# A Mamba-2 mixer slot: z formed right behind y, y kept in PSUM, squares in a tile of their own, gate half tiles paired in some slots

### Which function is being tuned?

```python
h = layernorm(x)                                   # x: 1024 tokens x 512
proj = h @ in_proj_w.T                             # gate 8192 | x, B, C 10240 | dt 128
hBC = silu(causal_conv4(proj[xBC]) + conv_b)       # per channel, 4 taps
x, B, C = split(hBC)                               # 128 heads x 64, 8 groups x 128 each
dt = softplus(proj[dt] + dt_bias); A_dt = -exp(A_log) * dt
# chunks of 128 tokens, per head:
L = exp(segment_sum(A_dt)); M = (C B^T) * L
y_diag = M @ (x * dt)
state  = decay * state + (B * decay)^T @ (x * dt)  # carried from chunk to chunk
y_off  = (C @ state) * exp(cumsum(A_dt))
y = y_diag + y_off + D * x
y = y * rsqrt(mean(y**2) + eps) * norm_w * silu(gate)
x = x + layernorm(y @ out_proj_w.T)
x = x + layernorm(ffn_int8(layernorm(x)))          # gated FFN, 1376 wide
```

### What does the change do?

- z of a slot is formed in that slot, right behind y, on VectorE; only its low part is left in the next slot.
- y is kept in PSUM: the state's share is scaled in its bank, the skip addition reads that bank and writes y in SBUF, the last addition writes into the bank of the diagonal product, and gating and squaring read it there. Only the first sum stays in SBUF.
- The squares go to a tile `ysq` (the place that `xskip` had); the next y no longer waits for GpSimd's sum. The diagonal product now waits for z and for the squares of the chunk before. GpSimd masks the next decays ahead of the sum of squares.
- The eight gate parts of a half step run as 1, 0, 2, 1, 0, 2, 0, 2 over its slots: two in the slots without a unit. The second of two goes to the bank of the output projection.
- The products of B and C, with the transposes of B, run for up to two chunks at a time, in the slots with one gate part or none, and are copied to SBUF together; those of a group's first chunk run at the end of the slot ahead.

The diff (one line of context; waits of the last stage and the first call of the copies are left out):

```diff
@@ -62 @@
 UNIT_SLOTS = [0, 1, 3, 4, 6]
+GATE_SLOTS = ((0,), (), (1, 2), (3,), (), (4, 5), (), (6, 7))
+SECOND_PARTS = (2, 5, 7)
+GROUP_CHUNKS = ((1,), (2, 3), (), (4,), (5, 6), (), (7,), ())
 COL_TILES = (slice(0, 64), slice(64, 128))
@@ -166 @@
         xdec = t("xdec", [128, HC])
-        xskip = t("xskip", [128, HC])
+        ysq = t("ysq", [128, HC])
         state = t("state", [128, HC])
@@ -177 @@
-        raws = [unit_raw[:, :, :], xskip[:, :].rearrange("p (k n) -> p k n", k=KT)]
+        raws = [unit_raw[:, :, :], ysq[:, :].rearrange("p (k n) -> p k n", k=KT)]
         xin = acc
@@ -266 @@
+        def slot_parts(hs, c):
+            return [p for p in (NCH * hs + XT + k for k in GATE_SLOTS[c]) if p < PARTS]
+        def parts_through(hs, c):
+            return min(PARTS, NCH * hs + XT + sum(len(GATE_SLOTS[i]) for i in range(c + 1)))
         def part_of(p):
@@ -278 @@
                 return psum[:, p % 2, :]
+            if p >= XT and (p - XT) % NCH in SECOND_PARTS:
+                return p_out
             return p_gate
@@ -441 @@
                 pool.wait_ge(sem["ysq"], m + 1)
-                pool.tensor_tensor(y[:, 0:256], y[:, 0:256], y[:, 256:512], ALU.add).then_inc(sem["sq_half"], 1)
+                pool.tensor_tensor(ysq[:, 0:256], ysq[:, 0:256], ysq[:, 256:512], ALU.add).then_inc(sem["sq_half"], 1)
                 pool.wait_ge(sem["sq_half"], m + 1)
                 if first_hs:
-                    pool.tensor_tensor(ssq[:, c, :], y[:, 0:128], y[:, 128:256], ALU.add).then_inc(sem["ssq"], 1)
+                    pool.tensor_tensor(ssq[:, c, :], ysq[:, 0:128], ysq[:, 128:256], ALU.add).then_inc(sem["ssq"], 1)
                     return
-                pool.tensor_tensor(y[:, 0:128], y[:, 0:128], y[:, 128:256], ALU.add).then_inc(sem["sq_tile"], 1)
+                pool.tensor_tensor(ysq[:, 0:128], ysq[:, 0:128], ysq[:, 128:256], ALU.add).then_inc(sem["sq_tile"], 1)
                 pool.wait_ge(sem["sq_tile"], m - NCH + 1)
-                pool.tensor_tensor(ssq[:, c, :], ssq[:, c, :], y[:, 0:128], ALU.add).then_inc(sem["ssq"], 1)
+                pool.tensor_tensor(ssq[:, c, :], ssq[:, c, :], ysq[:, 0:128], ALU.add).then_inc(sem["ssq"], 1)
@@ -549 @@
                                            per_head(tb[:, 2, c, :]), ALU.mult).then_inc(sem["xdt"], 1)
-                        if not start:
-                            square_sum(n - 1, (c - 1) % NCH, n <= NCH)
                         more = not (last and half)
@@ -555 @@
                             mask(n + 1, (c + 1) % 2, 8 * g + (8 * half + c + 1) // 2 + 1)
+                        if not start:
+                            square_sum(n - 1, (c - 1) % NCH, n <= NCH)
                         s = split_in(c, half, last)
@@ -638 @@
-            def tok_copies(n, g, half, c):
+            def tok_copies(n):
                 act.wait_ge(sem["xtr"], n + 1)
                 act.activation(xtok[:, :], p_tr, ACT.Copy).then_inc(sem["xtok"], 1)
-                if half == 0:
-                    act.wait_ge(sem["bg"], NCH * g + c + 1)
-                    act.activation(gb[:, c, :, :].rearrange("p a n -> p (a n)"), p_bg, ACT.Copy).then_inc(sem["gb"], 1)
+            def group_copies(g, chunks):
+                act.wait_ge(sem["bg"], NCH * g + chunks[-1] + 1)
+                act.activation(gb[:, chunks[0]:chunks[-1] + 1, :, :].rearrange("p c a n -> p (c a n)"),
+                               p_gate[:, 0:256 * len(chunks)], ACT.Copy).then_inc(sem["gb"], len(chunks))
@@ -668 @@
                 act.wait_ge(sem["z"], m + 1)
-                act.activation(y[:, :], y[:, :], ACT.Square).then_inc(sem["ysq"], 1)
+                if m > 0:
+                    act.wait_ge(sem["ssq"], m)
+                else:
+                    act.wait_ge(sem["unit_l"], PRE + 1)
+                act.activation(ysq[:, :], p_ydiag, ACT.Square).then_inc(sem["ysq"], 1)
@@ -775 @@
                             gate_tanh(3)
-                        if n + XT < PARTS:
-                            gate_tanh(n + XT)
+                        parts = slot_parts(hs, c)
+                        for p in parts:
+                            gate_tanh(p)
                         if 2 <= c < 2 + XT and more:
@@ -794 @@
                             act.wait_ge(sem["mmat"], n + 1)
-                            tok_copies(n + 1, g2, h2 % 2, (c + 1) % NCH)
+                            tok_copies(n + 1)
+                        next_group = half == 1 and c == NCH - 1 and not last
+                        if next_group or (half == 0 and GROUP_CHUNKS[c]):
+                            group_copies(g + half, (0,) if next_group else GROUP_CHUNKS[c])
                         if last and half == 1 and c >= 3:
@@ -820 @@
-            def add_skip(src, par, hs, c):
+            def add_skip(dst, src, par, hs, c):
                 for i in range(XT):
                     ic = slice(i * CHUNK, (i + 1) * CHUNK)
-                    mm = dve.scalar_tensor_tensor(y[:, ic], xch[par][:, i, chunk_cols(c)], dskip[:, hs, i:i + 1],
+                    mm = dve.scalar_tensor_tensor(dst[:, ic], xch[par][:, i, chunk_cols(c)], dskip[:, hs, i:i + 1],
                                                   src[:, ic], ALU.mult, ALU.add)
@@ -827 @@
-            def finish_y(m, c, hs, start):
+            def finish_y(m, c, hs):
                 dve.wait_ge(sem["ydiag"], m + 1)
                 if c == 0:
-                    if not start:
-                        dve.wait_ge(sem["ssq"], m)
-                    add_skip(p_ydiag, hs % 2, hs, c).then_inc(sem["y"], 1)
+                    add_skip(p_ydiag, p_ydiag, hs % 2, hs, c).then_inc(sem["y"], 1)
                 else:
                     dve.wait_ge(sem["y_skip"], 7 * hs + c)
-                    dve.tensor_tensor(y[:, :], y[:, :], p_ydiag, ALU.add).then_inc(sem["y"], 1)
+                    dve.tensor_tensor(p_ydiag, y[:, :], p_ydiag, ALU.add).then_inc(sem["y"], 1)
@@ -842 @@
                     dve.wait_ge(sem["zl"], m)
-                dve.tensor_tensor(by_tile(z[:, :]), by_tile(y[:, :]), sgate[:, :, chunk_cols(c)], ALU.mult
+                dve.tensor_tensor(by_tile(z[:, :]), by_tile(p_ydiag), sgate[:, :, chunk_cols(c)], ALU.mult
                                   ).then_inc(sem["z"], 1)
@@ -995 @@
                         if not start:
-                            gated(n - 1, (c - 1) % NCH)
                             z_low(n - 1)
@@ -1007 @@
                             gate_silu(3)
-                        if n + XT < PARTS:
-                            gate_silu(n + XT)
+                        parts = slot_parts(hs, c)
+                        for p in parts:
+                            gate_silu(p)
                         if unit is not None:
@@ -1014 @@
                             dve.wait_ge(sem["decay_in"], 32 * (7 * hs + c))
-                            dve.wait_ge(sem["ssq"], n)
-                            dve.tensor_tensor(y[:, :], p_yoff, row_decay[:, :], ALU.mult).then_inc(sem["yoff_e"], 1)
+                            dve.tensor_tensor(p_yoff, p_yoff, row_decay[:, :], ALU.mult).then_inc(sem["yoff_e"], 1)
                         if c < NCH - 1:
@@ -1025 @@
                             dve.wait_ge(sem["yoff_e"], 7 * hs + c)
-                            add_skip(y[:, :], half, hs, c).then_inc(sem["y_skip"], 1)
+                            add_skip(y, p_yoff, half, hs, c).then_inc(sem["y_skip"], 1)
                         if 0 < c < NCH - 1:
@@ -1030 @@
                             dve.tensor_tensor(state[:, :], state[:, :], p_state, ALU.add).then_inc(sem["s_new"], 1)
-                        finish_y(n, c, hs, start)
+                        finish_y(n, c, hs)
+                        gated(n, c)
                         if unit is not None:
@@ -1045 @@
             groups(dve, group)
-            gated(SLOTS - 1, NCH - 1)
             z_low(SLOTS - 1)
@@ -1103 @@
-            def to_tokens(n, c, par, g):
+            def to_tokens(n, c, par):
                 sl = slice(c * CHUNK, (c + 1) * CHUNK)
@@ -1108 @@
                 mm.then_inc(sem["xtr"], 1)
-                if par == 0:
-                    if n > 0:
-                        pe.wait_ge(sem["gate_silu"], n + XT)
-                    pe.matmul(p_bg[:, 0:128], b_ch[:, sl], c_ch[g % 2][:, sl], start=True, stop=True)
-                    pe.transpose(p_bg[:, 128:256], b_ch[:, sl], ident[:, :]).then_inc(sem["bg"], 1)
+            def group_products(g, chunks, parts_before):
+                if parts_before:
+                    pe.wait_ge(sem["gate_silu"], parts_before)
+                if NCH * g + chunks[0] > 0:
+                    pe.wait_ge(sem["gb"], NCH * g + chunks[0])
+                for i, c in enumerate(chunks):
+                    sl = slice(c * CHUNK, (c + 1) * CHUNK)
+                    pe.matmul(p_gate[:, 256 * i:256 * i + 128], b_ch[:, sl], c_ch[g % 2][:, sl], start=True, stop=True)
```

(37 more changed lines are left out.)

### Where does the old version spend its time?

One profiled execution on the slowest core, in us unless ns is written; L12 is line 12 of the kernel. 1 busy time (PEld: TensorE's weight loads), 2 busy tenths in 40 slices (PEclk: granted clock), 3 DMA queues, 4 the chain that ended last, 5 costly groups with the idle time before them and its releaser, 6 DMA issues. The chain is left out here.

```text
span 1982.8 us, 28230 instructions
## 1 busy us (share of the span) xinstructions
PE 1818.3 (92%) x9732; PEld 1409.9 (71%) x9732; DVE 1629.2 (82%) x2088; ACT 987.3 (50%) x2103; POOL 1205.9 (61%) x1219
## 2 busy tenths in 40 slices
PE   6999999999999999999999999999999999768996
PEld 5777777777677777777777777777777776546885
DVE  7788888888888888888888878888888888775777
ACT  5655545554545455454555555545545454443431
POOL 3675666575666666666657566666657566663533
PEclk9999999999999999999999999999999999889998
DMA  3423322222222232232223223222322223311211
GB/s 108 143 80 95 100 91 85 94 97 82 93 83 100 71 99 84 96 96 91 89 91 99 84 90 93 96 65 99 92 95 88 91 86 99 112 38 53 70 43 43
DMA packets 115165, 173.65 MB, mean 88 GB/s; under 512 B 13008, under 2 KB 76880, under 8 KB 110928
## 3 DMA queue, kind: packets, MB, share of 16 engines
q1 hardware_dynamic: 115024, 171.85, 27.4%
HBM read 166.44 MB, written 5.24 MB: 87 GB/s over the span
## 5 line engine op out<-in xcount | busy, mean ns | idle before, releaser
L636 ACT ACTIVATE abc<-abc,tabs 128x128 f32<-128x128 f32 x1024 | 312.8, 388 | 128.2 <-POOL abc L494 128.2
L814 DVE SCALAR_TENSOR_TENSOR xch<-psum,cw,xch 128x1023 f32<-128x1023 f32 x186 | 238.0, 1280 | 52.9 <-ACT xch L603 50.7
L648 ACT ACTIVATE zt_h<-z 128x512 fp32r<-128x512 f32 x128 | 80.8, 632 | 396.6 <-DVE z L843 396.6
L1071 PE MATMUL psum<-xt_h,unit_wh 128*128 128x512 f32 (+1 forms) x664 | 261.3, 393 | 18.2 <-POOL unit_wl L428 15.7
L442 POOL TENSOR_TENSOR y<-y 128x256 f32<-128x256 f32 x128 | 93.9, 734 | 274.6 <-ACT y L669 274.6
L824 DVE SCALAR_TENSOR_TENSOR y<-xch,dskip,y 128x128 f32<-128x128 f32 x448 | 255.3, 630 | 4.0
L1071 PE MATMUL psum<-xt_h,unit_wl 128*128 128x512 f32 (+1 forms) x664 | 258.0, 389 | 0.0
L1071 PE MATMUL psum<-xt_l,unit_wh 128*128 128x512 f32 (+1 forms) x664 | 257.9, 388 | 0.0
L548 POOL TENSOR_TENSOR xdt<-xtok,tabs 128x512 f32<-128x512 f32 x128 | 192.4, 1503 | 79.8 <-ACT xtok L641 79.8
L544 POOL TENSOR_TENSOR xdec<-xtok,tabs 128x512 f32<-128x512 f32 x112 | 129.2, 1154 | 157.6 <-ACT xtok L641 157.5
L1071 PE MATMUL psum<-xt_h,gate_wh 128*128 128x512 f32 x512 | 206.4, 403 | 14.6 <-issue 14.5
(11 more groups left out here) (178 smaller groups left out, 4253.3 us busy)
## 6 DMA issues: line engine op xcount, KB each, us to landing
abc<-acs_scratch SPq DMA_DIRECT2D x128, 512.0 KB, 4.5
row_decay<-decay_scratch SPq DMA_DIRECT2D x224, 128.0 KB, 3.2
unit_raw<-w_unit SPq DMA_DIRECT2D x79, 256.0 KB, 2.7
raw<-w_out SPq DMA_DIRECT2D x16, 1026.0 KB, 7.4
raw<-w_gate SPq DMA_DIRECT2D x16, 1024.0 KB, 4.8
f_raw<-w_unit SPq DMA_DIRECT2D x20, 256.0 KB, 2.6
down_raw<-w_down SPq DMA_DIRECT2D x11, 256.0 KB, 3.0
acc<-x SPq DMA_DIRECT2D x2, 1024.0 KB, 6.6
```

Of the source, the lines that this page charges most:

```text
L636: last = act.activation(abc[c % 2][:, h, :], abc[c % 2][:, h, :], ACT.Exp, bias=tabs[half][:, 0, c, h:h + 1])
L648: act.activation(zt_h[:, :, :], by_tile(z[:, :]), ACT.Copy).then_inc(sem["zh"], 1)
L814: dve.scalar_tensor_tensor(dst[:, j:TOK], prod[:, 0:TOK - j], w[:, 3 - j:4 - j], dst[:, j:TOK], ALU.mult, ALU.add).then_inc(sem["tap"], 1)
L1071: mm = pe.matmul(dst, a, b, start=(first and i == 0), stop=(last and i == n - 1))
```

### What were the times without the change?

| | |
|---|---|
| median of 3 runs | 1986.08 us (1984.86 to 1987.21) |
| profiled execution | 1984.55 us, span 1982.8 us |
| TensorE busy | 1818.3 us (92%) |
| VectorE busy | 1629.2 us (82%) |
| GpSimd busy | 1205.9 us (61%) |
| ScalarE busy | 987.3 us (50%) |
| granted TensorE clock, mean | 0.989 |

### What happened to the run time?

Change in run time: -0.28%.

The changed kernel takes 1980.31 us (median, 1973.8 to 1987.3) against 1985.01 us (1983.28 to 1987.69): a ratio of 0.9972, 95% interval 0.9959 to 0.9985. It is faster by 0.3%, where 3.2% were forecast, and lies outside the range of 1890 to 1960 us. A difference under 2% counts as the same, which had been given a chance of 4%.

The account below looks back on a forecast made before the run. TensorE was taken to set the pace, so only its idle time could be won: waits of 20 + 15 + 17 + 12 = 64 us off 1986 us gave 1922 us, with 1890 to 1960 us as the range.

Parts of the forecast that it names:

- the sum behind it: Four TensorE waits in the steady stage, 20 + 15 + 17 + 12 = 64 us, taken off 1986 us.
- the wait for xdec: TensorE's 22.8 us wait, in slots with little TensorE work; a second gate half there covers 17 us.
- the wait for the state: The yoff product's 14.6 us wait for VectorE's state, counted as gone since cheaper skip additions relieve VectorE by about 129 us.
- The way to the other side: Unit slots without a gate part uncover VectorE's taps and state update: 48 slots cost 139 us, about 2061 us; slower 0.06.
- TensorE bounds the stage: Steady stage: TensorE busy 376.2 of 400 us, no matmul added or removed, so only its idle time can be won.
- the B-C product's wait for the silu: TensorE's 20.2 us wait for the gate's silu, all counted as won: an older silu or slots without a gate part.
- The gate part's wait for the B-C copy: TensorE's wait ahead of a gate part, 0.70 us in the slot shown; mostly goes, for about 12 us in all.
- the 95 us of idle time: TensorE's idle time over 1,600 us of steady slots, taken as all to be won, besides a little in the last half step.

### Why the prediction missed

**The main cause.** Moving gate parts out of slots 1, 4 and 6 cost 109 us, nearly all of the 114 us that the rest of the change won. With one gate part in each slot and everything else as changed, the kernel took 1871 us; as changed it took 1980 us; before it took 1985 us. A gate part is 2.8 us of matmuls that wait for nothing new. In a slot with a unit these hid the time in which other engines finish what the slot needs next. Put into the slots without a unit, where TensorE's work was shortest, they evened out TensorE's load and uncovered the waits. In the 13 half steps that are alike, from 1 to 13, the change won nothing (1392.8 us before, 1395.5 us after), so the 5 us in the forecast direction are no support for the sum behind it.

**The step that failed: the wait for xdec.** This is TensorE's wait for the decayed input of the state product, which GpSimd makes. The prediction took its 22.8 us to fall in slots with little TensorE work, so that a second gate half there would cover 17 us of it. In half steps 1 to 14 the wait stands in slot 1, which has a unit: there GpSimd first splits the output weights for 6.44 us. Slot 1 lost its gate part, and the wait rose to 45.6 us. With one gate part moved from slot 2 to slot 1, and no other edit, the kernel took 1926 us, 54 us less. The sum of a wait over the kernel said how long it was; only a timeline could say in which slot, and the one of the kernel before already showed it.

**What the prediction did not have: the clock.** Behind 13 of 14 of these waits of 2.5 to 2.9 us TensorE's granted clock fell to 1.2 GHz, and the two products after it took 1.58 us longer where this was read off. For all 13 that is some 21 us, an estimate, listed as busy time. The waits in the same slot before the change (1.7 us at most in half steps 1 to 14) had no low clock behind them.

**The second step that failed: the wait for the state.** This is the wait of TensorE's product with the carried state (the yoff product) for VectorE's update of that state. It was counted as gone, since VectorE would be relieved of some 129 us of skip additions. The relief came (630 to 344 ns each) and the wait still rose from 14.6 to 35.9 us, in slots 5 and 7. The reason is the length of a chain, not VectorE's load: taps, scaling, skip and state can start only when the unit of slot 4 or 6 has been computed (VectorE sat idle 3.48 us ahead of them), and TensorE's slot without a gate part ends before they do. Putting the state update ahead of the skip gave nothing (1985 us), as the yoff product then waited for the skip: y in PSUM has made the skip a reader of that product's bank. With a gate part in each slot the wait was 1.1 us. Putting the parts of slots 4 and 6 back, on top of that of slot 1, took the kernel from 1926 to 1871 us, another 55 us: the wait for the state (36.4 us) and the gate part's wait for the B-C copy (12.2 us) make up most of it.

**The way to the other side was half right.** The prediction named the right slots: unit slots that lose 2.9 us of matmuls, 48 of them, 139 us. The measured cost is 109 us. But what it saw uncovered was VectorE's chain alone, and only if VectorE were no quicker, at a chance of 6%. Half of the cost (54 us) stood behind GpSimd in slot 1, and the other half came although VectorE was quicker. That 139 us lie near 109 us is in part luck: each slot was charged its whole gate part, while the waits uncovered were about 2.7 us with a low clock behind them in slot 1 and 0.8 to 1.5 us behind slots 4 and 6.

**What was right, and what was too small.** TensorE bounds the stage and no matmul is saved; the B-C product's wait for the silu (20.2 us) went. The gate part's wait for the B-C copy did not go (12.2 us were left of 14.5 us); with a gate part in each slot it did. The gain of the rest was mis-sized as well: 64 us were forecast with the gate parts moved, and 114 us were there without moving them. That is more than the 95 us of idle time that were taken as all that could be won. In the 13 alike half steps, with one gate part each, TensorE's idle time fell from 79 to 11 us, and its busy time too, from 1314 to 1293 us with the same matmuls at the full clock; why the busy records got shorter is not shown. The slots of the last two half steps, from 190 to 169 us, gave most of the rest.

**What the 114 us are made of** is known in part. With one gate part in each slot, single products, a skip in SBUF (657 ns) and a wait for the sum of squares each cost nothing when brought back alone (1872, 1870 and 1865 us), and z in the next slot cost 20 us. The last three together cost 53 us, against 13 us as the sum of the three alone. So they stand in for each other. That each gives VectorE room, of which one alone is enough, is argued and not shown: with the three back, TensorE's longest wait was for the squares that follow z (28.5 us from 120 to 1,600 us), and the wait for the state came to 7.7 us. The other 60 us up to the kernel before were not split. In that same run the steady stage no longer shows the waits of the kernel before for the gate's silu, for the unit's low part and for xdec (19.4, 15.7 and 15.3 us from 120 to 1,600 us); the gating read from PSUM (1215 to 691 ns), the squares in a tile of their own and the paired products were still in it, and which of them ended these waits stays open.

### What carries over to other kernels?

Before evening out the load of the busiest engine, ask of each piece of work what it hides where it stands. Here a block of independent matmuls was worth most in the slot with the longest chain on other engines, even though that slot was among the longest. Read waits slot by slot and not by their sum, and work out each slot's other chains against its new length. When a tile moves to a shared bank, add its readers to what the bank's next writer waits for.

### What did the runs show of the hardware?

- A wait of 2.5 to 2.9 us between dense matmuls, once in a half step, was followed by TensorE at 1.2 GHz in 13 of 14 half steps (matmul starts 0.43 us apart against 0.24). A wait of 1.1 to 1.2 us with one of 0.7 us shortly behind it was followed by it in 2 of 7 half steps.
- VectorE operations with two operands in SBUF lengthened beside GpSimd. Of the 448 skip additions before the change, the 203 that met almost no GpSimd instruction (under 5% of their time) took 345 ns and the 207 that lay almost wholly beside one (over 95%) 914 ns. With a PSUM operand, after the change, the two kinds took 343 and 344 ns. The low part of z went from 725 to 1247 ns when it came to run beside GpSimd.
